# A graph network with attention: edge rows gathered once per block of 128 edges

### What is the reference?

```python
# GCN convolution, twice (widths 128 and 64)
agg = segment_sum(h[src] * norm[:, None], dst, num_segments=N)
# GAT layer, three times (H = 4 heads, F = 64)
h = (x @ W).reshape(num_nodes, H, F)
e = leaky_relu(al_s[src] + al_d[dst], 0.2)
emax = segment_max(e, dst, num_segments=num_nodes)
ee = exp(e - emax[dst])
denom = segment_sum(ee, dst, num_segments=num_nodes)
alpha = ee / (denom[dst] + 1e-16)
out = segment_sum(alpha[:, :, None] * h[src], dst, num_segments=num_nodes)
```

### What does the change do?

Rows are gathered once per block, not once per item: 98 steps of 8 (784 gathers) in place of 104 (832) in each pass. The slots become a ring of 48 blocks (RB) in all passes, and a block that belongs to two items is read twice from its slot. The preparation makes one table, item_of, which has for each step the 8 slots and the 8 tiles of its items, and two more: need_of (how many block steps must have landed before an item step) and free_of (how many items must have been used before a block step may be gathered). GpSimd reads free_of for each step and raises `landed` halfway through the next step. TensorE (gcn) and VectorE and ScalarE (gat) read the slots into registers and address each row by them: in gat_pass the product is one instruction per item in place of one per two, and the pick one per item in place of one per superstep. VectorE's and TensorE's loops there run six supersteps per turn instead of three, and TensorE's transposition for the next superstep is issued before its second group of look-ups instead of behind it. In prepare_edges the source nodes are transposed, no longer brought into item order by matmuls, and item_f lies in net.x.

```diff
+BSTEPS = -(-KT // (2 * HALF)) * 2
+RB = 6 * HALF
...
+                dve.wait_ge(ringed, 1)
+                for s in range(2):
+                    ch.link(dve.scalar_tensor_tensor(out=slot_f[:, s * IC:(s + 1) * IC], in0=bank[4 + s][0:1, 0:IC],
+                                                     scalar=-float(RB), in1=k_all[0:1, s * IC:(s + 1) * IC],
+                                                     op0=ALU.mult, op1=ALU.add))
+                ch.link(dve.tensor_copy(net.item_of[:, :, 0, :],
+                                        slot_f[:].rearrange("o (q j) -> o q j", j=HALF)))
...
 
+def gather_blocks(pool, net, table, slots, index, gathered, indexed, go, landed, freed):
+    def row(s, j):
+        pool.indirect_dma_start(slots[:, s * HALF + j, :], None, table,
+                                bass.IndirectOffsetOnAxis(ap=index[:, s, j:j + 1], axis=0)).then_inc(gathered[s], 16)
+    def step(q, s, turn, first=False):
+        if not first:
+            pool.wait_ge(freed, pool.value_load(net.free_of[0:1, bass.ds(q, 1)], min_val=1, max_val=NIP))
+            pool.sem_inc(go, 1)
+        pool.wait_ge(indexed, q + 1)
+        pool.sem_inc(go, 1)
+        for j in range(HALF // 2):
+            row(s, j)
+        if not (first and s == 0):
+            pool.wait_ge(gathered[(s - 1) % 6], (turn if s else turn - 1) * P + P)
+            pool.sem_inc(landed, 1)
+        for j in range(HALF // 2, HALF):
+            row(s, j)
+    for s in range(6):
+        step(s, s, 0, first=True)
+    with pool.Fori(1, BSTEPS // 6) as i:
+        for s in range(6):
+            step(i * 6 + s, s, i)
+    for s in range(2):
+        step(BSTEPS - 2 + s, s, BSTEPS // 6)
+    pool.wait_ge(gathered[1], (BSTEPS // 6) * P + P)
+    pool.sem_inc(landed, 1)
 def index_step(act, columns, index, gathered, indexed, q, h, turn):
...
+                slot = [pe.alloc_register(f"{name}_s{j}") for j in range(HALF)]
+                flat_rows = rows[:].rearrange("p n w -> p (n w)")
                 def sum_up(q, s, turn, fresh=False):
-                    pe.wait_ge(gathered[s], turn * P + P)
+                    pe.load(slot, net.flat_items[:, bass.ds(q * SUP, HALF)])
+                    pe.wait_ge(landed, pe.value_load(net.need_of[0:1, bass.ds(q, 1)], min_val=1, max_val=BSTEPS))
+                    pe.sem_inc(reached, 1)
...
-                        pe.matmul(sums[j % 4][:, 0:width], onehot[:, s, j, :], rows[:, s, j, :],
+                        at = pe.snap(slot[j], min_val=0, max_val=RB - 1) * width
+                        pe.matmul(sums[j % 4][:, 0:width], onehot[:, s, j, :], flat_rows[:, bass.ds(at, width)],
                                   start=True, stop=True).then_inc(summed, 1)
...
-        rows = net.x[:, 0:RING * SUP * GW].rearrange("p (s j w) -> p s j w", s=RING, j=SUP)
+        flat_rows = net.x[:, 0:RB * GW]
+        rows = flat_rows.rearrange("p (n w) -> p n w", w=GW)
...
+                gather_blocks(pool, net, table, rows, index, gathered, indexed, go, landed, ready)
...
-                def multiply(b, s, m):
-                    pair, in_half = slice(2 * m, 2 * m + 2), slice(2 * m % HALF, 2 * m % HALF + 2)
-                    half = msg[:, (2 * s + m // 4) % RING, in_half, 0:D]
-                    dve.tensor_tensor(half.rearrange("p j (h f) -> p j h f", f=HID),
-                                      rows[:, s, pair, 0:D].rearrange("p j (h f) -> p j h f", f=HID),
-                                      over(weight[:, pair, :], HID), ALU.mult).then_inc(ready, 1)
+                def multiply(b, s, k):
+                    row = flat_rows[:, bass.ds(dve.snap(slot[k % HALF], min_val=0, max_val=RB - 1) * GW, D)]
+                    out = msg[:, (2 * s + k // HALF) % RING, k % HALF, 0:D]
+                    dve.tensor_tensor(out.rearrange("p (h f) -> p h f", f=HID), row.rearrange("p (h f) -> p h f", f=HID),
+                                      over(weight[:, k, :], HID), ALU.mult).then_inc(ready, 1)
+                def load_items(b, u):
+                    dve.load(slot + tile[u * HALF:(u + 1) * HALF],
+                             net.flat_items[:, bass.ds(b * (2 * SUP) + u * SUP, SUP)])
...
                 def begin_logits(b, s):
                     dve.wait_ge(joined, b + 1)
-                    ch.mark(dve.tensor_tensor(lg[:, 0, 0:SUP, :], rows[:, s, :, D:GW],
+                    ch.mark(dve.tensor_tensor(lg[:, 0, 0:SUP, :], cols[:].rearrange("p h k -> p k h"),
...
+                    load_items(b, 0)
                     multiply(b, s, 0)
+                    multiply(b, s, 1)
                     if not first:
                         add(b - 1, 14)
-                    multiply(b, s, 1)
+                    multiply(b, s, 2)
+                    multiply(b, s, 3)
                     if not first:
                         add(b - 1, 15)
-                    dve.load(tile[0:8], net.t_of[0:1, bass.ds(b * SUP, 8)])
...
-                    dve.load(tile[8:16], net.t_of[0:1, bass.ds(b * SUP + 8, 8)])
-                    multiply(b, s, 2)
+                    multiply(b, s, 4)
+                    multiply(b, s, 5)
...
-                    multiply(b, s, 4)
+                    load_items(b, 1)
+                    multiply(b, s, 8)
+                    multiply(b, s, 9)
...
                 def pick(b, s, turn):
 
+                    act.wait_ge(landed, act.value_load(net.need_of[0:1, bass.ds(b * 2 + 1, 1)], min_val=1,
+                                                       max_val=BSTEPS))
+                    act.sem_inc(reached, 1)
                     for u in range(2):
-                        act.wait_ge(gathered[2 * s + u], turn * P + P)
-                    act.activation(cols[:].rearrange("p h k -> p k h"), rows[:, s, :, D:GW], ACT.Copy)\
-                        .then_inc(picked, 1)
+                        act.load(slot, net.flat_items[:, bass.ds((b * 2 + u) * SUP, HALF)])
+                        for j in range(HALF):
+                            at = act.snap(slot[j], min_val=0, max_val=RB - 1) * GW + D
+                            last = act.activation(cols[:, :, u * HALF + j], flat_rows[:, bass.ds(at, HEADS)], ACT.Copy)
+                    last.then_inc(picked, 1)
...
                     if not last:
+                        turn_over(b + 1, early=first)
                         look_up(b + 1, n, turn_next, 1)
-                        turn_over(b + 1, early=first)
```

More of the change, by code:

```diff
@@ L59 @@
 AX = mybir.AxisListType.X
+assert BSTEPS % 6 == 2 and BSTEPS * HALF <= KP and NIP - (NT - 1) <= BSTEPS * HALF and NIP <= 18 * RB
 assert NS * SUP == NIP and NS % RING == 1 and NIP % P == P // 2
@@ L234, in prepare_edges @@
         subtracted, measured = st.sem("subtracted"), st.sem("measured")
+        wrap, past = st.sb("wrap", [17, 1]), st.sb("past", [17, NIP])
+        slot_f, need_i, need_f = st.sb("slot_f", [1, NIP]), st.sb("need_i", [1, STEPS], I32), st.sb("need_f", [1, STEPS])
+        last_i, last_t = st.sb("last_i", [1, BSTEPS], I32), st.sb("last_t", [1, BSTEPS])
+        ringed = st.sem("ringed")
         drained, masked, rowed, saved = st.sem("drained"), st.sem("masked"), st.sem("rowed"), st.sem("saved")
@@ L241, in _ @@
                           allow_small_or_imprecise_dtypes=True).then_inc(padded, 1)
-                for t, v in ((src_i, 0), (dst_i, PAD_DST), (prev_i, PAD_DST), (next_i, PAD_DST)):
+                for t, v in ((src_i, 0), (dst_i, PAD_DST), (prev_i, PAD_DST), (next_i, PAD_DST), (last_i, 0)):
                     pool.memset(t[:], v).then_inc(padded, 1)
@@ L260, in _ @@
             def _(sp):
-                sp.wait_ge(padded, 5)
+                sp.wait_ge(padded, 6)
                 n = 0
@@ L267, in _ @@
                         n += 1
-                sp.wait_ge(loaded, 16 * n)
+                sp.dma_start(last_i[:, 6:BSTEPS],
+                             bass.AP(dst.tensor, dst.offset + HALF * P - 1, [[0, 1], [HALF * P, BSTEPS - 6], [1, 1]]))\
+                    .then_inc(loaded, 16)
+                sp.wait_ge(loaded, 16 * (n + 1))
                 sp.dma_start(next_i[:, :, 0:P - 1], dst_i[:, :, 1:P]).then_inc(rows, 16)
@@ L284, in _ @@
                 ch = Chain(dve, chain)
-                dve.wait_ge(loaded, 16 * 6)
-                dve.wait_ge(padded, 6)
+                dve.wait_ge(loaded, 16 * 7)
+                dve.wait_ge(padded, 7)
                 ch.link(dve.tensor_scalar(low_i[:], dst_i[:], 7, None, ALU.arith_shift_right))
@@ L294, in _ @@
                 dve.wait_ge(ready, 1)
-                for c in range(2 * KC):
+                for c in range(3 * KC):
                     dve.wait_ge(turned, c + 1)
-                    t = (hi_t, lo_t)[c // KC]
+                    t = (hi_t, lo_t, net.src_col)[c // KC]
                     dve.tensor_copy(t[:, c % KC * P:(c % KC + 1) * P], bank[c % 8][:, 0:P]).then_inc(copied, 1)
-                dve.wait_ge(copied, 2 * KC)
+                dve.wait_ge(copied, 3 * KC)
                 def low_rows(h, col):
@@ L357, in _ @@
```

(105 more changed lines are left out.)

39 lines of the change are left out of this document (22 added, 17 removed).

### What did one profiled run look like?

One profiled execution on the slowest core, in us unless ns is written; L12 is line 12 of the kernel. 1 busy time (PEld: TensorE's weight loads), 2 busy tenths in 40 slices (PEclk: granted clock), 3 DMA queues, 4 the chain that ended last, 5 costly groups with the idle time before them and its releaser, 6 DMA issues. The chain is left out here.

```text
span 7845.9 us, 105393 instructions
## 1 busy us (share of the span) xinstructions
PE 5030.0 (64%) x21871; PEld 3584.3 (46%) x21873; DVE 3963.9 (51%) x11254; ACT 1173.2 (15%) x3527; POOL 4408.9 (56%) x4638
## 2 busy tenths in 40 slices
PE   2454554433334896777774778775677774489996
PEld 2444444433333554444443444443444442477875
DVE  9533333211114214777776677777577776811012
ACT  5111111000000221000003000003000002222221
POOL 9277777577774002777771777772677773022221
PEclk9766666555556787777777777777778776599998
DMA  0334343222221003656663565563565664155656
GB/s 9 105 131 133 129 133 120 76 77 80 77 80 38 8 0 126 190 182 191 189 187 104 181 190 185 186 189 96 185 190 184 188 190 141 38 164 172 181 171 198
DMA packets 613008, 1058.18 MB, mean 135 GB/s; under 512 B 195797, under 2 KB 364956, under 8 KB 612764
## 3 DMA queue, kind: packets, MB, share of 16 engines
q1 hardware_dynamic: 422592, 605.82, 23.3%
q0 software_dynamic: 183808, 443.70, 19.9%
q10 hardware_dynamic: 6364, 6.40, 0.2%
HBM read 913.69 MB, written 140.93 MB: 134 GB/s over the span
## 5 line engine op out<-in xcount | busy, mean ns | idle before, releaser
L1493 POOL DMA_INDIRECT x<-gat_rows,gat_pass_index x2496 | 2375.7, 952 | 830.3 <-issue 726.9
L1905 PE MATMUL gat_pass_sum<-gat_pass_msg,gat_pass_onehot 128*128 128x264 f32 x4992 | 2050.5, 534 | 525.3 <-DVE gat_pass_msg L1563 351.6
L535 POOL DMA_INDIRECT gcn_pass_rows<-gcn_rows,gcn_pass_index x1664 | 1574.0, 946 | 651.0 <-issue 457.1
L1905 PEld LDWEIGHTS gat_pass_sum<-gat_pass_msg,gat_pass_onehot 128*128 128x128 f32 x4992 | 1020.6, 241 | 1157.5 <-DVE acc L1552 620.1
L699 PE MATMUL gcn_pass_sum<-gcn_pass_rows,gcn_pass_onehot 128*128 128x128 f32 (+1 forms) x3328 | 767.8, 425 | 1204.4 <-DMA gcn_pass_rows<-gcn_rows,gcn_pass_index 1204.4
L699 PEld LDWEIGHTS gcn_pass_sum<-gcn_pass_rows,gcn_pass_onehot 128*128 128x128 f32 x3328 | 722.2, 329 | 1251.7 <-issue 1138.6
L656 DVE TENSOR_TENSOR acc<-acc,gcn_pass_sum 128x128 f32 (+1 forms) x1664 | 423.5, 255 | 1540.2 <-PE gcn_pass_sum L699 1356.6
L1552 DVE TENSOR_TENSOR acc<-acc,gat_pass_sum 128x264 f32 x2496 | 1049.1, 420 | 185.0 <-issue 123.2
L1563 DVE TENSOR_TENSOR gat_pass_msg<-x,gat_pass_weight 128x512 f32<-128x512 f32 x1248 | 838.9, 672 | 61.9 <-issue 61.7
L2448 DVE TENSOR_SCALAR moe_xe<-moe_x,moe_scale,moe_shift 128x256 f32<-128x256 f32 x112 | 55.7, 539 | 794.9 <-DMA moe_w<-in_L_ffn_W_dram 784.3
L2395 POOL DMA_INDIRECT slot_rows<-moe_y,moe_target x112 | 110.1, 983 | 596.2 <-DVEq L2458 577.4
(11 more groups left out here) (394 smaller groups left out, 5604.0 us busy)
## 6 DMA issues: line engine op xcount, KB each, us to landing
gat_pass_onehot<-hot SPq DMA_DIRECT2D x156, 1024.0 KB
moe_w<-in_L_ffn_W_dram SPq DMA_DIRECT2D x112, 1024.0 KB
gat_pass_hot_t<-hot_t SPq DMA_DIRECT2D x156, 512.0 KB
hot<-gcn_pass_onehot SPq DMA_DIRECT2D x104, 512.0 KB, 3.4
gcn_pass_onehot<-hot SPq DMA_DIRECT2D x104, 512.0 KB
x<-gat_rows,gat_pass_index POOLq DMA_INDIRECT x2496
gcn_pass_rows<-gcn_rows,gcn_pass_index POOLq DMA_INDIRECT x1664
hot_t<-gcn_pass_turned_sb SPq DMA_DIRECT2D x104, 256.0 KB, 2.1
```

The lines of the kernel that those rows point to most:

```text
L535: pool.indirect_dma_start(slots[:, h, j, :], None, table, bass.IndirectOffsetOnAxis(ap=index[:, h, j:j + 1], axis=0))\
L1493: pool.indirect_dma_start(rows[:, s // 2, s % 2 * HALF + j, :], None, table, bass.IndirectOffsetOnAxis(ap=index[:, s, j:j + 1], axis=0))\
L1905: pe.matmul(sums[k % 4][:, 0:MW], onehot[:, s, k, :], msg[:, (2 * s + k // HALF) % RING, k % HALF, :], start=True, stop=True).then_inc(sum ...
```

### How long did it take before?

| | |
|---|---|
| time, median of 3 runs | 7833.07 us (7832.13 to 7857.02) |
| profiled execution, its own time | 7848.53 us |
| its span | 7845.9 us |
| GpSimd (POOL) busy | 4408.9 us (56%) |
| TensorE (PE) busy | 5030.0 us (64%) |
| VectorE (DVE) busy | 3963.9 us (51%) |
| ScalarE (ACT) busy | 1173.2 us (15%) |
| granted TensorE clock, mean | 0.739 |

### What happened to the run time?

The kernel now needs 3.4% more time.

The changed kernel takes 8105.33 us (median of 4, 8091.93 to 8134.75) against 7834.03 us: ratio 1.0344, 95% interval 1.031 to 1.0379. The profiled execution spans 8133.0 us, 287 us more than before.

What follows compares the result with a forecast made beforehand. The prediction took GpSimd's row gathers to set the pace in all five edge passes. From 7833 us it took 85 for the two gcn passes and 75 for the three gat passes: about 7675 us, range 7570 to 7800.

Steps and rivals of the forecast that it cites:

- Fewer gathers shorten the gcn passes: Two gcn passes: 48 fewer gathers of 1.24 us on GpSimd keep 40 to 45 us a pass, about 85 in all.
- the register read on GpSimd: GpSimd, each of 98 steps: register read and two semaphore instructions add 0.15 to 0.2 us, some 15 to 20 a pass.
- a further 0.4 us: VectorE in the gat passes: the added register reads cost 0.4 us more per superstep.
- the gathers' gain: Gat passes: fewer gathers bring the superstep from 20.1 to 19.6 us, 25 us a pass.
- The slack of 2.6 us: Gat passes: VectorE's 2.6 us idle per superstep before the scan takes up the consumers' added work and is about used up.
- The pick: ScalarE, gat passes: one activation of 0.31 us becomes sixteen of about 0.2; with register reads 4 to 6 us before the scan.
- the strongest way to a slower kernel: Gat passes: ScalarE's pick and register reads take 8 us or more, superstep 22 us, about 8050 us total; slower had 0.14.
- The products: VectorE, gat passes: eight products of 0.67 us become sixteen of about 0.42, overlapped some 0.3 to 0.6 us more.
- the 75 forecast: Three gat passes together: 75 us gained, at 25 us a pass.

### Why was the prediction wrong?

**The main cause.** The change makes VectorE read sixteen registers where it read eight, twice per superstep, and make each product's address from them. In the gat passes VectorE's issue time ahead of its products rose by 1.55 us a superstep (1.95 against 0.40 us), 242 us in all. Two costs came with it: VectorE's waits for TensorE on the way to the maxima grew by 175 us, while TensorE's granted clock fell (0.70 against 0.75 in the same stretch), and the loop's turns took 141 us in place of 101. A shorter wait ahead of the scan gave 139 us back. With the slot registers and their addresses taken out, the reads of the tile numbers back at their former places, the products made from a fixed tile and all else left (784 gathers, sixteen picks, sixteen products, loops of six), the kernel took 7712.5 us in place of 8105.3. The gat passes lost 402 us; without the slot registers 417 us came back, with the clock at 0.78 and the waits for TensorE and the dear turns gone. Whether the lower clock lengthened these waits or only went with them, no run separates.

**Fewer gathers shorten the gcn passes: right, and too cautious.** The forecast was 85 us for the two, with 15 to 20 us a pass given up for the register read on GpSimd. They gained 122 us, 61 us each, which is 48 gathers at 1.25 us: GpSimd's register read shows no price behind its gathers. The larger gain is not what made the forecast fail.

**Register reads on VectorE, "a further 0.4 us" a superstep: the term that failed.** It was worked out from the 0.42 us that the kernel before shows ahead of a product for one read of eight registers; that kernel makes two such reads a superstep, and the other stood ahead of the fading sums, where the timelines show 0.22 to 0.33 us of idle time with it and 0.15 to 0.22 without, so it hardly showed. The term measured 1.55 us of issue, since there are two reads of sixteen, both on the path between the weights and the next ones. That the gathers' gain would remain, 0.5 us a superstep, hung on it.

**The slack of 2.6 us: the second failure.** The prediction let the gathers set the pace of the gat passes too, and counted VectorE's idle time ahead of the scan, 2.6 us a superstep, as slack that could take up the consumers' new work. With half of the gathers left out of the kernel before, 2.0 us of that idle time stayed, and the superstep came down only from 20.1 to 19.4 us in two passes and to 18.2 in the other. The engine named behind the wait (TensorE) was the one that made it: four sums and look-ups stand ahead of the transposition. Gathers and consumers were nearly in balance, so even half of the gathers gave no more than 0.7 to 1.9 us a superstep, and work added to the consumers showed.

**The pick.** The prediction put it at 4 to 6 us and made it the strongest way to a slower kernel, at about 8050 us. It takes about 4 us and costs nothing: with one activation in its place the kernel took 8114.5 us. The slower time came near that figure by luck, on another engine.

**The products.** The forecast of 0.3 to 0.6 us more busy time for sixteen products in place of eight was right: 927.6 against 838.9 us in all, 0.57 a superstep. But it costs no time: without the slot registers the kernel took 7718.4 us with products in pairs and 7712.5 us with single ones.

**What the prediction did not have.** The turns of the loop: 14 of the changed kernel's 21 turns cost about 8 us, but there were 21 in place of 45, so in sum they add about 40 of the 402 us. And ScalarE's numbering, the writing of gather indices ahead of time, which near the end of a pass waits for gathers that are not yet due, while GpSimd waits for slots and VectorE for the weights that stand behind the numbering: two supersteps of 28 to 30 us a pass in place of about 22, some 39 us for three passes. It also held back the runs without slot registers, 7712 to 7771 us, where five or six supersteps of a pass took 23 to 28 us; VectorE's wait for the weights came to 101 us where sixteen single products were made without slot registers, against 53 us in the changed kernel and 1 us before. That may be why the three passes gained only 15 us there, against the 75 forecast. This last is read from the traces alone.

### What carries over to other kernels?

Before taking work off the engine that sets the pace, find out how far the next one is behind: a run with half of that work left out shows it, where an idle time ahead of a wait does not. Count register reads and loop code on a busy engine as work on the path, at the measured price of the number read at once, and see what stands ahead of them. When two engines count in different units (items and blocks here), look at each in-order engine for a wait that moves ahead of its need as the counts drift apart.

### What did the runs show of the hardware?

Ahead of a product behind a read of eight registers VectorE was idle for 0.41 us, behind a read of sixteen for 0.9 to 1.1 us. GpSimd's read of one register ahead of eight gathers costs nothing that the gathers' times show: they follow one another every 1.25 us, as before.

The turn of a loop on VectorE cost nothing, about 3.3 us or 8 to 9 us, with the same loop body in three passes: nothing in the second pass of the kernel before, 3.0 to 4.6 us in its first and third; after the change 3.2 to 4.2 us in the first pass and 7.8 to 9.1 in the others. The core's instruction DMA queue (q14) follows these prices: from the first scan of a pass to its last it moved 81, 7 and 82 packets in the three passes of the kernel before, and 70, 77 and 77 after the change, where the two passes of seven long turns have seven packets more than the first. The Trainium skill (Runtime: NRT & Kernel Launch, Instruction fetch mechanics) says that "a taken branch whose target isn't in the current 2-page window forces a DMA fetch of the target page before execution can continue". The traces agree: turns that cost nothing go with a queue that is nearly still, and dearer turns with more packets. The queue's count is for all engines of the core, and why one pass needs a packet more per turn than another with the same loop is not settled.
